# Gated cross-attention and feed-forward on one core: the last batch's feed-forward gets its own buffers and shares a program with the step before it

**Profiler page.** One profiled execution on the slowest core, in us unless ns is written; L12 is line 12 of the kernel. 1 busy time (PEld: TensorE's weight loads), 2 busy tenths in 40 slices (PEclk: granted clock), 3 DMA queues, 4 the chain that ended last, 5 costly groups with the idle time before them and its releaser, 6 DMA issues.

```text
span 628.6 us, 10792 instructions
## 1 busy us (share of the span) xinstructions
PE 519.7 (83%) x3419; PEld 331.1 (53%) x3456; DVE 514.7 (82%) x1290; ACT 474.2 (75%) x1160; POOL 221.2 (35%) x210
## 2 busy tenths in 40 slices
PE   1577797879998999899989999999999987772733
PEld 1565475557655755575557546754675554340311
DVE  2799987979788978888888898889888967976683
ACT  0598999998878888888888887888798857842150
POOL 1333232004542463246233724281337222712310
PEclk9698998989999999999999999999999978967768
DMA  8822423111011101010101010101000000000000
GB/s 284 259 68 73 145 68 114 46 52 35 1 39 47 34 1 52 35 35 1 51 35 35 1 52 35 35 1 51 34 2 1 1 34 1 1 1 33 0 1 34
DMA packets 15241, 28.75 MB, mean 46 GB/s; under 512 B 3793, under 2 KB 5841, under 8 KB 15185
## 3 DMA queue, kind: packets, MB, share of 16 engines
q1 hardware_dynamic: 8640, 14.68, 7.0%
q0 software_dynamic: 3488, 12.85, 6.2%
q10 hardware_dynamic: 3056, 0.54, 0.5%
HBM read 23.87 MB, written 4.19 MB: 45 GB/s over the span
## 4 chain that ended last, share of the span: by engine, by line
PE 49%; DVE 22%; ACT 16%; issue 7%; POOL 2%; ACTq 2%; another core or an unknown queue 0%; DVEq 0%
PE bank_t L826 6%; PE bank_s L767 6%; PE bank_u L787 5%; PE bank_g L787 4%; PE bank_a L780 4%; PE bank_a L774 3%; ACT prob L571 3%; PE bank_o L780 3%; PE bank_g L774 3%; PE bank_o L866 3%; DVE prob L1233 2%; DVE q L1153 2%; PE bank_g L993 2%; ACT rows L597 1%; DVE rows L1271 1%
## 5 line engine op out<-in xcount | busy, mean ns | idle before, releaser
L571 ACT ACTIVATE prob<-prob,neg_max 128x256 f32<-128x256 f32 x256 | 127.1, 504 | 14.5 <-DVE neg_max L1233 14.4
L1233 DVE CUSTOM_DVE_ANT_0 prob<-bank_s,mask_sb 128x256 f32<-128x256 f32 x256 | 95.6, 420 | 12.7 <-PE bank_t L826 7.5
L360 POOL TENSOR_TENSOR up<-up,wgu_scale 128x512 f32<-128x512 f32 (+1 forms) x42 | 52.3, 1245 | 103.1 <-ACT up L551 103.1
L582 ACT ACTIVATE probT<-bank_t 128x512 f32<-128x512 f32 x128 | 74.2, 588 | 14.9 <-PE bank_t L826 11.5
L826 PE MATMUL bank_t<-ident,prob 128*128 128x128 f32 x512 | 78.1, 284 | 8.6 <-ACT prob L571 5.7
L826 PEld LDWEIGHTS bank_t<-ident,prob 128*128 128x128 f32 x512 | 58.2, 143 | 36.9 <-issue 18.8
L767 PE MATMUL bank_s<-kf,qf 32*128 32x256 f32 x512 | 73.4, 404 | 5.0 <-DVE neg_max L1233 4.4
L370 POOL TENSOR_TENSOR up<-gate,up 128x512 f32<-128x512 f32 (+1 forms) x48 | 64.0, 1334 | 21.8 <-DVE up L1295 17.3
L767 PEld LDWEIGHTS bank_s<-kf,qf 32*128 32x128 f32 x512 | 44.2, 186 | 28.2 <-issue 13.8
L375 POOL TENSOR_TENSOR x<-x,y 128x512 f32<-128x512 f32 x14 | 18.1, 1295 | 98.9 <-DVE y L1426 98.9
L485 ACT ACTIVATE mag<-t_sb,ts 128x512 f32<-128x512 f32 (+1 forms) x48 | 32.6, 679 | 23.8 <-DVE ts L1420 19.0
(11 more groups left out here) (200 smaller groups left out, 1164.3 us busy)
## 6 DMA issues: line engine op xcount, KB each, us to landing
x_in<-in_x_dram SPq DMA_DIRECT2D x8, 512.0 KB, 3.4
c_in<-in_ctx_dram SPq DMA_DIRECT2D x8, 512.0 KB, 4.2
out_dram<-x POOLq DMA_DIRECT2D x8, 512.0 KB, 3.2
t_sb<-in_L_ffn_w_down_dram POOLq DMA_DIRECT2D x4, 704.0 KB, 6.0
mask_sb<-in_mask_BxSxS_ff_dram SPq DMA_DIRECT2D x8, 256.0 KB, 4.5
kf<-in_L_xattn_wq_dram SPq DMA_DIRECT2D x1, 1024.0 KB, 7.0
probT<-in_L_xattn_wk_dram SPq DMA_DIRECT2D x1, 1024.0 KB, 12.6
qf<-in_L_xattn_wv_dram SPq DMA_DIRECT2D x1, 1024.0 KB, 16.7
```

Source lines behind the costliest of these rows:

```text
L360: pool.tensor_tensor(up[:, c % 2, 0:w], up[:, c % 2, 0:w], wu_scale[:, off:off + w], ALU.mult).then_inc(s["u_scaled"], 1)
L571: ins = act.activation(prob[:, head_par, t, :], prob[:, head_par, t, :], ACT.Exp, bias=neg_max[:, head_par, t:t + 1], scale=-1.0, accum_ou ...
L582: act.activation(probT[:, (slot + 3) % 4, :, :].rearrange("p a b -> p (a b)"), T_BANK[(slot + 1) % 2][:, :], ACT.Copy).then_inc(s["turned_ ...
L1233: ins = dve.tensor_tensor_reduce(prob[:, hp, t, :], S_BANK[hp][:, t * L:(t + 1) * L], mask_sb[:, hb, t, :], -1.0, 3.4e38, ALU.add, ALU.min ...
```

**Old kernel.**

| what | value |
|---|---|
| median of three runs | 633.0 us (627.8 to 635.57) |
| the profiled execution's own time / its span | 630.42 us / 628.6 us |
| TensorE matmul / weight load busy | 519.7 / 331.1 us |
| VectorE busy | 514.7 us |
| ScalarE / GpSimd busy | 474.2 / 221.2 us |
| mean granted TensorE clock | 0.943 |
| chain that ended last, by engine | PE 49%, DVE 22%, ACT 16%, issue 7% |

**Computes.**

```
x: (8, 256, 512)   ctx: (8, 256, 512)   mask: (8, 256, 256)   H = 16 heads of 32
def xattn(x, cond):                          # 8 batches
    q = w8a8_linear(x, wq, bq)               # int8 rows and weights with scales
    k = cond @ wk.T + bk ; v = cond @ wv.T + bv
    attn = softmax(q @ k.T / sqrt(32) + mask)
    return w8a8_linear(attn @ v, wo, bo)
def ffn(x):                                  # 512 -> 1408 -> 512
    qx, sx = fp8_rows(x[:, up_index])
    g, u = qlinear(qx, w_gate), qlinear(qx, w_up)
    t = silu(g) * u
    return qlinear(fp8_rows(t[:, down_index]), w_down)
x = x + tanh(g_xattn) * xattn(layernorm(x), ctx)
out = x + tanh(g_ffn) * ffn(layernorm(x))
```

**Patch.** The feed-forward's blocks take their buffers, banks and semaphores from a table, `FFN`. The last batch gets entries of its own: buffers that earlier stages have left free (`x_in`, `c_in`, `raw_o`, `wkT`, `wvT`, `wqT`, `v_sb`), new small tiles and a new `q8_last`, the two score banks in place of g and u, and semaphores `s_last`. The eighth and ninth steps become one order per engine, `tail_order(k, e)`, where `k` are the eighth step's blocks and `e` the last batch's, interleaved. All other orders are laid out anew too, with the same blocks in another order. GpSimd's wait for an output store moves from behind the store to the next write of that buffer, and a few waits are added at the head of the last batch's blocks, where a reused buffer must be free.

```diff
+        q8_last = sb("q8_last", [P, NT * I], BF16)
...
+        gate_up_last = raw_o[:, :, :].rearrange("p (m a) b -> p m a b", m=2)
+        FFN = ((x2, gate, up, th, (t_sb[:, 0, :], t_sb[:, 1, :]), q8, mag, x2T, *turned_views(turned[:, :]), stats2, mv2, ve2, rstd2,
+                x2s, ts_, G_BANK, U_BANK),
+               (x_in, gate_up_last[:, 0], gate_up_last[:, 1], c_in[:, 1, :],
+                tuple(w[:, :, :].rearrange("p c o -> p (c o)")[:, 0:I] for w in (wkT, wvT)),
+                q8_last[:, :], v_sb[:, 0],
+                c_in[:, 0, :].bitcast(BF16).rearrange("p (c n) -> p c n", c=CC),
+                *turned_views(wqT[:, :, :].rearrange("p c o -> p (c o)")[:, 0:IC * P]), stats2_last, mv2_last,
+                var2_last[:, 0, :], var2_last[:, 1, :], x2s_last, ts_last, S_BANK[0], S_BANK[1]))
...
+        s_last = {n: sem(n + "_last") for n in names[names.index("oqT_ps"):names.index("stored")]}
...
             def blocks(b, par, A, NEW, OLD, D, W):
-                B2 = b - 2
+                d, f = (2, s_last) if b == NB + 1 else (b, s)
+                B2 = d - 2
+                (x2, gate, up, th, t_sb, q8, mag, x2T, turned, xT, tT, stats2, mv2, ve2, rstd2, x2s, ts_, G_BANK,
+                 U_BANK) = FFN[1 if b == NB + 1 else 0]
...
                 def x2_add(slot):
+                    need(pool, s["stored"], 16 * B2)
...
                 def out_store(slot):
...
-                    pool.wait_ge(s["stored"], 16 * (b - 1))
...
                 def oqT_turn(slot):
                     pe.wait_ge(s["o_rounded"], b - 1)
+                    if not OLD:
+                        pe.wait_ge(s["masked"], 16 * NB)
...
# TensorE, the tail
-            def ninth_step_order(k):
-                k.oqT_turn(0); k.y_project(0); k.x2T_turn(5); k.gate_project(5); k.up_project(5); k.gate_project(6)
...
+            def tail_order(k, e):
+                k.head_turn(0); k.oqT_turn(0); k.head_score(1); k.head_turn(1); k.group_pv(1); k.head_turn(2)
...
+                k.group_pv(13); k.up_project(10); k.o_turn(14); k.gate_project(10); e.oqT_turn(0); e.y_project(0)
+                k.tT_turn(11); k.down_project_low(12); k.down_project_high(12); k.tT_turn(13); k.down_project_low(14)
+                k.down_project_high(14); e.x2T_turn(5); e.gate_project(5); e.up_project(5); e.gate_project(6)
...
# VectorE, the tail
+            def tail_order(k, e):
...
+                k.gate_scale(10); k.t_mul(10); k.o_norm(14); k.o_norm(15); k.gate_scale(11); k.o_max(15); k.o_max(14)
+                k.o_scales(15); k.t_sum_0(10); k.t_mul(11); k.t_sub_0(10); k.t_sum_1(10); k.t_mul_last(11)
+                k.t_sub_1(10); e.oqT_low(0); k.t_sum_2(11); k.t_scales(11); k.t_sub_2(11); e.y_scale(1); k.t_sum_0(12)
+                k.tT_low(12); e.x2_stats(2); k.t_sum_1(12); k.t_sub_0(12); k.t_sub_1(12); e.x2_centre(3)
+                k.t_sum_2(13); k.y2_scale(13); k.t_sub_2(13); e.x2_max(3); k.tT_low(14); e.x2_sum_0(4); e.x2_sub_0(4)
+                e.x2_sum_1(4); e.x2_sub_1(4); e.x2T_copy(5); k.y2_scale(15); e.gate_scale(6); e.gate_scale(7)
...
-            eighth_step_order(blocks(NB, 0, False, False, True, True, False))
-            ninth_step_order(blocks(NB + 1, 1, False, False, False, True, False))
+            tail_order(blocks(NB, 0, False, False, True, True, False), blocks(NB + 1, 1, False, False, False, True, False))
```

More of the change, by code:

```diff
@@ L140, in build @@
         x2s = sb("x2s", [P, 6, NT])
+        stats2_last = sb("stats2_last", [P, NT, 6])
+        mv2_last = sb("mv2_last", [P, NT, 2])
+        var2_last = sb("var2_last", [P, 2, NT])
+        x2s_last = sb("x2s_last", [P, 6, NT])
+        ts_last = sb("ts_last", [P, 5, NT])
+        q8_last = sb("q8_last", [P, NT * I], BF16)
         x2T = sb("x2T", [P, CC, N], BF16)
@@ L336, in x2_add @@
                 def x2_add(slot):
+                    need(pool, s["stored"], 16 * B2)
                     for t in range(NT):
-                        pool.wait_ge(s["y_scaled"], 2 * B2 + t + 1)
-                        pool.tensor_tensor(x2[:, t, :], rows[:, t, :], x_plus[:, par, t, :], ALU.add).then_inc(s["x2_ready"], 1)
+                        pool.wait_ge(f["y_scaled"], 2 * B2 + t + 1)
+                        pool.tensor_tensor(x2[:, t, :], rows[:, t, :], x_plus[:, par, t, :], ALU.add).then_inc(f["x2_ready"], 1)
                 def x2_var(slot):
[L342 to L345, removed]
+                    need_alone(pool, (s["pow_const"], 1), (f["x2_moments"], d - 1))
+                    pool.tensor_scalar(ve2[:, :], mv2[:, :, 1], EPS_LN, None, ALU.add).then_inc(f["x2_var"], 1)
+                    pool.wait_ge(f["x2_var"], 2 * B2 + 1)
+                    pool.tensor_tensor(rstd2[:, :], ve2[:, :], neg_half[:, :], ALU.pow).then_inc(f["x2_var"], 1)
                 def x_plus_bias(slot):
@@ L358, in up_scale @@
                     off, w = CHUNKS[c % NCH]
-                    pool.wait_ge(s["u_ready"], 1 + 6 * B2 + c + 1)
-                    pool.tensor_tensor(up[:, c % 2, 0:w], up[:, c % 2, 0:w], wu_scale[:, off:off + w], ALU.mult).then_inc(s["u_scaled"], 1)
+                    pool.wait_ge(f["u_ready"], 1 + 6 * B2 + c + 1)
+                    pool.tensor_tensor(up[:, c % 2, 0:w], up[:, c % 2, 0:w], wu_scale[:, off:off + w], ALU.mult).then_inc(f["u_scaled"], 1)
                 def gate_up(slot):
@@ L479, in mag_t @@
                 def mag_t(t, k):
-                    act.wait_ge(s["t_scaled"], 8 * B2 + 4 * t + 4)
+                    act.wait_ge(f["t_scaled"], 8 * B2 + 4 * t + 4)
                     off, w = CHUNKS[k]
                     J = NT + NCH * t + k
[L484 to L487, removed]
+                    need(act, f["q8_ready"], JOBS * B2 + J - 1)
+                    act.activation(mag[:, J % 2, 0:w], t_sb[t][:, off:off + w], ACT.Abs, scale=ts_[:, 4, t:t + 1])
+                    act.activation(t_sb[t][:, off:off + w], t_sb[t][:, off:off + w], ACT.Copy,
+                                   scale=ts_[:, 3, t:t + 1]).then_inc(f["mag_ready"], 1)
                 def mag_x2(t):
-                    act.wait_ge(s["x2_scaled"], 5 * B2 + 5)
-                    need(act, s["q8_ready"], JOBS * B2 + t - 1)
+                    act.wait_ge(f["x2_scaled"], 5 * B2 + 5)
+                    need(act, f["q8_ready"], JOBS * B2 + t - 1)
                     act.wait_ge(s["wf_ready"], W_UNITS)
                     act.activation(mag[:, t, :], rows[:, t, :], ACT.Abs, scale=x2s[:, 4, t:t + 1])
-                    act.activation(rows[:, t, :], rows[:, t, :], ACT.Copy, scale=x2s[:, 3, t:t + 1]).then_inc(s["mag_ready"], 1)
+                    act.activation(rows[:, t, :], rows[:, t, :], ACT.Copy, scale=x2s[:, 3, t:t + 1]).then_inc(f["mag_ready"], 1)
                 def k_out(hf):
@@ L524, in oqT_high @@
                 def oqT_high(slot):
-                    act.wait_ge(s["oqT_ps"], b - 1)
-                    act.wait_ge(s["d_ps"], 1 + 2 * B2)
-                    act.activation(turned[:, 2 * N:4 * N], U_BANK[:, :], ACT.Identity, bias=-ROUND).then_inc(s["oq_out_act"], 1)
+                    act.wait_ge(f["oqT_ps"], d - 1)
+                    if not OLD:
+                        act.wait_ge(s["q_ps"], 2 * NB)
+                    act.wait_ge(f["d_ps"], 1 + 2 * B2)
+                    act.activation(turned[:, 2 * N:4 * N], U_BANK[:, :], ACT.Identity, bias=-ROUND).then_inc(f["oq_out_act"], 1)
                 def k_out_1(slot):
@@ L542, in tT_high @@
                     else:
-                        act.wait_ge(s["d_ps"], 1 + 2 * B2 + 1)
-                    act.activation(turned[:, 8 * P:IC * P], half(U_BANK)[:, 0:(IC - 8) * P], ACT.Copy).then_inc(s["tT_out_act"], 1)
+                        act.wait_ge(f["d_ps"], 1 + 2 * B2 + 1)
+                    act.activation(turned[:, 8 * P:IC * P], half(U_BANK)[:, 0:(IC - 8) * P], ACT.Copy).then_inc(f["tT_out_act"], 1)
                 def up_copy(slot):
@@ L635, in gate_tanh @@
                     w = CHUNKS[c % NCH][1]
-                    act.wait_ge(s["g_ready"], 1 + 6 * B2 + c + 1)
-                    act.wait_ge(s["t_ready"], 1 + 6 * B2 + c)
-                    act.activation(th[:, 0:w], gate[:, c % 2, 0:w], ACT.Tanh, scale=0.5).then_inc(s["tanh_done"], 1)
+                    act.wait_ge(f["g_ready"], 1 + 6 * B2 + c + 1)
+                    act.wait_ge(f["t_ready"], 1 + 6 * B2 + c)
+                    act.activation(th[:, 0:w], gate[:, c % 2, 0:w], ACT.Tanh, scale=0.5).then_inc(f["tanh_done"], 1)
                 def unit_copy(slot):
@@ new lines, in first_step_order @@
+                k.head_probT(15)
+            def second_step_order(k):
+                k.head_probT(0); k.ctxT_copy(0); k.unit_mag(0); k.unit_copy(1); k.head_exp(0); k.ctxT_copy(1)
+                k.head_exp(1); k.x_centre(0); k.head_probT(1); k.unit_mag(2); k.head_exp(2); k.head_probT(2)
+                k.unit_copy(3); k.head_exp(3); k.k_out_0(3); k.group_oT(1); k.x_round(2); k.head_probT(3)
```

(101 more changed lines are left out.)

389 lines of the change are left out of this document (170 added, 219 removed).

**After the run.** The kernel now needs 3.2% less time.

The changed kernel took 609.37 us, the median of four runs (608.15 to 611.52), against 630.95 us for the kernel before in the same comparison (the 633.0 us from which the prediction counts is the median of three runs; this comparison has a fourth, of 628.9): ratio 0.9678, 95% interval 0.9641 to 0.9714. The profiled execution's span is 606.4 us (628.6 before). TensorE's matmul busy time went from 519.7 to 525.3 us, VectorE's from 514.7 to 513.5, ScalarE's from 474.2 to 477.2, GpSimd's from 221.2 to 223.4, and the mean granted TensorE clock from 0.943 to 0.942. So no engine's work fell by more than 1.3 us; what went away is idle time.

A forecast was written before the change was run, and what follows sets the result against it. It took TensorE's queue to bound the steady steps and a chain, not TensorE, the tail; 13 us off the tail, with the other new orders at zero, give or take 5, led from 633.0 to 620 us, 608 to 632 in 8 of 10 cases.

The forecast's parts named there:

- the steady steps at zero: Six steady steps: their new orders put at zero, since TensorE has under 3 us of slack in a step.
- the 13 us that it counted on in the tail: Tail, from 506 us: the last batch's gate matmuls start some 65 us after 506, not 78; 13 us off.
- the same zero: New orders of the first two and the six steady steps together: zero, give or take 5 us in all.
- the forecast one: Tail: the last batch's piece ahead of its gate matmuls runs beside the second half of batch six's feed-forward.
- All 13 us: Tail ahead of the last batch's first gate matmul: the whole gain, 65 us after 506 in place of 78.
- 57.1 us of VectorE's work and 8 us of its idle: Tail to the first gate matmul: the eighth step's 46.4 us and the piece's 10.7, plus some 8 us idle left.
- TensorE's 9.7 us of waiting for q8: Second half of batch six's feed-forward: its own chain leaves TensorE waiting 9.7 us, beside which the piece can run.
- the piece: Last batch, rounded rows at 567.3 to first gate matmul at 584.2: 16.7 us, VectorE busy 10.72, TensorE 4.03.
- The last 44.4 us: First gate matmul of the last batch to the end: keeps its chain, passed between VectorE and TensorE; no gain.
- the moved wait free: Wait for the output store: moving it, like the new semaphores, costs nothing that a row shows.
- strongest way to a slower kernel: Steady order opens 2 us of new TensorE idle in each of six steps, 12 us in all; ends near 632 us.

**Why the prediction was right in its direction and short in its size.**

**Main cause.** The kernel got faster, by 21.6 us (630.95 to 609.37), because idle time went away in two places, TensorE's in the six steady steps and that of TensorE and VectorE in the tail (the part behind the steady steps), less a start that got slower. In the profiles TensorE's idle in the steady steps fell from 15.03 us to 1.53 with their new orders alone, and in the tail of the changed kernel from 51.0 us to 34.2. The change laid out the orders of the whole program anew, and not the tail's alone. With the six steady steps' new orders alone the kernel took 614.98 us against 631.85, ratio 0.9767; with the merged tail alone 620.15, ratio 0.9805; with the new orders of the first two steps alone 633.47 against 629.60, ratio 1.0063. The product of the three is 0.964, the whole change 0.968 (0.9641 to 0.9714).

**The step that failed: the steady steps at zero.** The prediction read "TensorE has under 3 us of slack in a steady step, so little is to be won there", and put the new orders at zero, give or take 5 us. The reading was right and the conclusion wrong: 368.51 us of steady steps held 353.48 us of TensorE work, so 15.03 us of idle, more than the 13 us that it counted on in the tail. The new order took 13.5 of these; with it alone the six steps took 355.07 us with 353.54 of work. The slack was read for one step and not multiplied by six. The 2.2 us saved in each step make 13 us, as much as the whole gain that was forecast for the tail.

**The start was in the same zero.** The new first and second steps lose about 4 to 6 us: the changed kernel with the old ones took 603.61 us against 629.60, ratio 0.9595. The zero for all the new orders, give or take 5 us, hid a gain of some 13 us and this loss. Why the new start is slower stays open.

**The tail: its sum was met in part by luck, and its terms were not met.** 13 us were forecast and 13.16 came in this pair of profiles, from the end of the steady steps to the end of the kernel (121.10 to 107.94 us). The mechanism was the forecast one: with the last batch's blocks put behind the eighth step's again, own buffers and all, the tail was 121.21 us and the kernel 624.47. But the profile of the kernel before holds the longest of four old tails, as the same cuts in every profiled kernel show (us; the start ends where ScalarE first rounds the attention rows, in the second step, and the steady steps end six such roundings later):

| profiled kernel | start | six steady steps | tail to the last batch's first gate matmul | from there to the issue of the last store | behind it |
|---|---|---|---|---|---|
| before | 138.99 | 368.51 | 76.70 | 37.91 | 6.49 |
| before, new steady orders | 138.45 | 355.07 | 73.91 | 37.80 | 6.47 |
| before, new start | 142.94 | 371.70 | 73.07 | 38.05 | 6.54 |
| before, new steady order on TensorE only | 141.14 | 460.70 | 73.74 | 37.80 | 6.52 |
| changed | 143.02 | 355.44 | 69.51 | 33.50 | 4.93 |
| changed, old start | 142.23 | 355.46 | 68.37 | 33.49 | 4.85 |
| changed, old start and steady orders | 141.85 | 368.96 | 71.67 | 33.49 | 4.83 |
| changed, last batch behind the eighth step | 141.89 | 358.70 | 79.48 | 36.87 | 4.86 |

The four old tails take 117.7 to 121.1 us and the three merged ones 106.7 to 110.0, some 10.5 less in the mean; the merged tail alone measured 11.7 less over its runs. What differs among the old tails lies ahead of the first gate matmul, where the granted clock was 0.80 in the kernel before and 0.84 to 0.86 in the other three. The terms were these:

- All 13 us were to come ahead of the last batch's first gate matmul, and only 7.19 did in this pair (76.70 to 69.51 us), some 4.5 between the means of the table. The prediction added up 57.1 us of VectorE's work and 8 us of its idle for this stretch, from 1.5 us earlier. The work was 53.6 us, and the idle 15.9 (69.51 - 53.58). Of that, 12.9 lies in the first 44.32 us, where VectorE is busy 31.41 and the heads of the last attention still go around by TensorE and ScalarE.
- TensorE's 9.7 us of waiting for q8 (the rounded rows that `down_project` multiplies) were put down to batch six's feed-forward, as a gap that the piece could fill. 9.4 of them ended at 608.28 us, at the last batch's own turn, with nothing behind it to fill them; 6.2 us are there still.
- The last 44.4 us were to stay, and they lost 6.0. Of the 4.4 up to the last store's issue, some 2 to 3.4 are TensorE's clock, an estimate from its busy time: the stretch's 92 matmuls took 21.6 to 21.9 us at a granted 0.77 in three profiles of the old tail, 23.01 at 0.75 with the steps apart, and 19.56 at 0.88 interleaved. The rest, 1 to 2.4, is left to the new order of the blocks. Ahead of the interleaved stretch TensorE was at work right up to it, on the other batch's down projection. With the steps apart it had stood waiting 10.6 us for the rows just ahead of the turn. Another 1.6 is the end: from the issue of the last store it takes 4.8 to 4.9 us in all four profiled kernels in which GpSimd no longer waits for that store, and 6.5 in the four profiled with the old program's wait. SyncE waits for it at the end of all eight. The prediction had called the moved wait free; it was not moved alone, so that the 1.6 us are its doing is likely and not shown.

**Against the rival.** The prediction's strongest way to a slower kernel was a steady order that opens 2 us of new idle a step. It was the right place to look and the wrong sign, and it shows how near the danger was: TensorE's new steady order with the old ones of VectorE and ScalarE made a step 78.83 us and the kernel 721.67 in its one run.

On the clock the Trainium skill agrees with rows of this case to within some 10%: "TensorE: Matmul & The Clock Gate", section "Wait — 56ns, not 53.3ns?", gives 426.7 ns from start to start for 512 columns at the low level and 215.7 at the high. In the changed kernel eight such matmuls of the last output projection took 3.61 us, 451 ns each, in a stretch granted 0.53 (from 542.78 to 567.97 us). In the steady steps, at 1.00, four took 0.86 us, 215 ns each, and the last batch's first sixteen gate and up matmuls took 3.80 us, 238 ns each.

**What to carry to other kernels.**

Multiply the slack of the bounding engine by the number of steps before calling it small: 2.5 us in a 61 us step that is repeated six times held 15 us, of which new orders won 13.5, as much as the whole reworked tail or more. The engines' orders are one schedule and have to be judged together: TensorE's new order without the others' cost 17.4 us a step. Each stage of a re-laid schedule is judged by itself: the change carried a start that cost some 4 to 6 us under gains of 16.9 and 11.7. A chain's tail shrinks when other work is laid into its waits; buffers of its own are what lets that be written, but with the steps still apart the tail was as long as before (121.21 us). And a gain of a few microseconds in one stage is read from several profiles: the old tail alone differed by 3.4 us from one to another.

**What the hardware showed that was not expected.**

Work laid into TensorE's waits also paid behind them: the last batch's matmuls ran at a granted 0.87 to 0.88 in all three profiled kernels with the interleaved tail, in place of 0.75 to 0.77. That is worth some 2 to 3.4 us (estimated from the busy time of the same 92 matmuls, 19.56 in the changed kernel against 21.6 to 23.01 us), though none of them had been taken out. The stretch just ahead keeps a low clock, and there it costs little, since VectorE is busy 22.17 of its 25.19 us:

```profile
542.78:567.97 25.19, 17.93 (x68) 8.45 (x69) 22.17 (x43) 10.48 (x18) 3.01 (x3) 0.53 0.00 0
567.97:577.11 9.14, 7.76 (x34) 2.83 (x35) 7.93 (x12) 1.78 (x3) 6.65 (x6) 1.00 0.15 57
```

In the two other kernels with this tail the same stretch was granted 0.72: TensorE was busy 3.3 us less in it, and it took 24.59 and 24.66 us, only 0.5 to 0.6 less.

The end of the program behind the last store is 1.6 us shorter in the four profiled kernels in which GpSimd doesn't wait for that store, though SyncE waits for it in all eight. In the waits of SyncE's queue the one that follows the landing is 3.0 us in the four with GpSimd's wait and 1.5 in the four without. The four differ in their whole tail from the others, so that the wait is the cause is likely and not shown.
